# Narrow cross attentions: reciprocal moved ahead of the second maxima, and three steps of TensorE reordered

**Profile.** The page is one execution under the profiler, slowest core; times in us unless marked ns, Lnnn a source line. Parts: engine busy times, 40 slices in busy tenths (PEclk is TensorE's granted clock), DMA queues, the critical chain, the costliest instruction groups (busy, mean ns, idle before and its releaser), DMA issues. The chain is left out here.

```text
span 2680.7 us, 52921 instructions
## 1 busy us (share of the span) xinstructions
PE 1979.7 (74%) x17188; PEld 1291.8 (48%) x17188; DVE 1676.9 (63%) x4320; ACT 941.6 (35%) x1961; POOL 1005.6 (38%) x1781
## 2 busy tenths in 40 slices
PE   3888867739998677777757889887676222699856
PEld 1555544436665344444446566676443111466632
DVE  2666657754445566566523799637676766588659
ACT  0343323322221344444433444440232333355421
POOL 3334321020000377777853344462210445344310
PEclk9999978859999799999979799998788555699959
DMA  4000000000000010001000000000000000000000
GB/s 125 2 0 0 1 1 1 0 0 1 0 0 28 1 26 19 18 18 26 19 18 2 11 0 0 1 0 31 1 0 0 0 0 0 1 1 0 1 4 28
DMA packets 23690, 25.94 MB, mean 10 GB/s; under 512 B 4704, under 2 KB 19488, under 8 KB 23456
## 3 DMA queue, kind: packets, MB, share of 16 engines
q1 hardware_dynamic: 23584, 24.58, 3.6%
HBM read 13.04 MB, written 2.10 MB: 6 GB/s over the span
## 5 line engine op out<-in xcount | busy, mean ns | idle before, releaser
L980 DVE TENSOR_REDUCE negmax<-bank 128x2 f32<-128x512 f32 x256 | 164.4, 685 | 98.2 <-PE bank L1207 97.9
L1916 POOL TENSOR_TENSOR E<-E,recips 128x512 f32<-128x512 f32 x128 | 134.0, 1047 | 236.9 <-DVE recips L1875 236.7
L1068 POOL TENSOR_TENSOR prob<-prob 128x256 f32<-128x256 f32 x256 | 180.2, 739 | 0.0
L378 POOL TENSOR_SCALAR_AFFINE_SELECT prob<-prob 128x256 f32<-128x256 f32 x256 | 99.8, 408 | 205.9 <-ACT prob L419 205.9
L1128 ACT ACTIVATE prob<-bank 128x512 f32<-128x512 f32 x256 | 132.2, 602 | 118.0 <-PE bank L1230 118.0
L306 DVE TENSOR_REDUCE negmax<-bank 128x2 f32<-128x512 f32 (+1 forms) x192 | 123.7, 686 | 74.7 <-PE bank L480 74.7
L2059 PE MATMUL bank<-KX,xT 128*128 128x512 f32 x256 | 146.7, 658 | 19.7 <-ACT KX L1970 15.6
L160 POOL TENSOR_SCALAR veps<-mv 128x2 f32<-128x2 f32 x160 | 35.6, 222 | 322.2 <-DVE mv L191 319.7
L419 ACT ACTIVATE prob<-bank 128x384 f32<-128x384 f32 x256 | 106.3, 496 | 140.6 <-PE bank L506 140.6
L1062 POOL TENSOR_SCALAR_AFFINE_SELECT prob<-prob 128x256 f32<-128x256 f32 x256 | 99.2, 416 | 126.0 <-ACT prob L1128 121.8
L162 POOL TENSOR_TENSOR rstd<-veps,minus_half 128x2 f32<-128x2 f32 x192 | 137.3, 715 | 16.0
(11 more groups left out here) (345 smaller groups left out, 5272.1 us busy)
## 6 DMA issues: line engine op xcount, KB each, us to landing
shared<-recips SPq DMA_DIRECT2D x64, 128.0 KB, 3.2
out_x<-X SPq DMA_DIRECT2D x16, 128.0 KB, 1.8
row_tile<-in_rows SPq DMA_DIRECT2D x1, 1792.0 KB, 13.7
weights_first<-in_L_w SPq DMA_DIRECT2D x3, 512.0 KB, 5.7
sums<-Oraw SPq DMA_DIRECT2D x64, 16.0 KB, 1.7
ctxT<-in_ctxT SPq DMA_DIRECT2D x2, 256.0 KB, 9.3
weights_first<-in_L_w SPq DMA_DIRECT2D x2, 256.0 KB, 4.7
weights_second<-in_L_w SPq DMA_DIRECT2D x2, 256.0 KB, 3.2
```

The source lines that it names most:

```text
L378: pool.affine_select(out=b[:, 0:3:2, :], in_=b[:, 0:3:2, :], compare_op=ALU.is_ge, fill=0.0, base=0, pattern=[[0, 2], [1, P]], channel_mul ...
L980: dve.tensor_reduce(negmax[:, qt, :].rearrange("p (g j) -> p g j", g=G)[:, g0:g0 + 2, 2 * jp + odd], two_groups(bank), AX_X, ALU.max, nega ...
L1068: pool.tensor_tensor(out=exps[:, 0:T], in0=exps[:, 0:T], in1=exps[:, T:2 * T], op=ALU.add).then_inc(s.summed, 1)
L1916: pool.tensor_tensor(out=by_head(E[u]), in0=by_head(E[u]), in1=recips[u][:, :].unsqueeze(2).to_broadcast([P, HU, TC]), op=ALU.mult).then_i ...
```

**Starting point.**

| what | before |
|---|---|
| median of 3 runs | 2684.54 us (2682.8 to 2686.41) |
| the profiled execution: its time, its span | 2682.75 us, 2680.7 us |
| busy share of the span: PE, DVE, ACT, POOL | 74%, 63%, 35%, 38% |
| span of the maxima of both attentions (L648) | from 386.8 us to 2053.7 us |
| stretch 400 to 540 us (first attention), granted clock | 0.84 to 480 us, 0.89 behind |
| one batch in that stretch, from the first maxima's products on PE to the next | 9.9 us |
| keys and values projected on PE, start to the start of what follows | 0.64 us |
| values to the next products on PE (PE L805 <- DVE V L640) | 27.1 us in 13 waits |

**Reference program.**

```python
def _L2_xattn_ref(x, z, Wq, Wkv, Wo):
    Q = (x @ Wq.T).reshape(B, xN, NUM_HEADS, HEAD_DIM)
    KV = (z @ Wkv.T).reshape(B, zN, 2, NUM_HEADS, HEAD_DIM)
    K = KV[:, :, 0]
    V = KV[:, :, 1]
    attn = jnp.einsum('bqhd,bkhd->bhqk', Q, K) * SCALE
    attn = jax.nn.softmax(attn, axis=-1)
    O = jnp.einsum('bhqk,bkhd->bqhd', attn, V).reshape(B, xN, DIM)
    return O @ Wo.T

x = x + _L2_xattn_ref(_layernorm(x, axis=-1), ctx_512, ...)
```

**Change tried.** On DVE the reciprocal and the multiplication of batch n - 1 move ahead of the second maxima of batch n + 1. On PE the keys and values of batch n + 1 are projected ahead of the queries of batch n + 2. The output projection of batch n - 1 stands at the end of step n; before, it stood near the start of step n + 1. The order of uses of the bank FC changes with it. The programs of ScalarE and GpSimd stay as they are.

```diff
-    fc = bank_order([("out", -2), ("x", 2), ("q", 2)], first=[("x", 0), ("q", 0), ("x", 1), ("q", 1)])
+    fc = bank_order([("x", 2), ("q", 2), ("out", -1)], first=[("x", 0), ("q", 0), ("x", 1), ("q", 1)])
...
                 if has(n, -2):
                     final(n - 2)
                 steps[0]()
+                if has(n, -1):
+                    normalise(n - 1, 1 - p)
                 if nx:
                     maxima(n + 1, 1)
                     spread(n + 1)
-                if has(n, -1):
-                    normalise(n - 1, 1 - p)
-                if nx:
                     keys_values(n + 1, 1 - p)
                 steps[1]()
...
             def body(n, p):
                 if has(n, 1):
                     maxima(n + 1, 0, 1 - p)
-                if has(n, -2):
-                    out(n - 2, p)
                 if has(n, -1):
                     pe.wait_ge(s.b_free, fb("kv", n - 1) + 1)
                     numerators(n - 1, 1 - p)
...
                 scores(n, p)
+                if has(n, 1):
+                    project_kv(n + 1, 1 - p)
                 if has(n, 2):
                     project_q(n + 2, p)
                 if has(n, 1):
-                    project_kv(n + 1, 1 - p)
                     shift(n + 1)
+                if has(n, -1):
+                    out(n - 1, 1 - p)

             def epilogue():
-                out(B - 2, 0)
                 pe.wait_ge(s.b_free, fb("kv", B - 1) + 1)
                 numerators(B - 1, 1)
                 denominators(B - 1, 1)
```

**After the run.**

| | before | changed |
|---|---|---|
| median | 2683.67 us (2681.84 to 2686.41) | 2710.99 us (2708.78 to 2712.28) |
| span of the profiled execution | 2680.7 us | 2706.8 us |

A forecast was written before the change was run, and what follows sets the result against it. The prediction took the loop through DVE, PE, the query projection and ScalarE's query copy to bound a batch: 10.2 us against 9.9. Over 26 batches, 26 x 0.3 is 8 us more, giving 2693 us, range 2680 to 2702.

The forecast's parts named there:

- The shape of the new loop: Both attentions: query copy and last exponentials enter the loop through DVE, PE and ScalarE; 10.2 us a batch against 9.9.
- DVE's shorter loop: Strongest alternative: if the query copy has slack, 9.2 us a batch, 26 x 0.7 us off, about 2666 us; faster 0.17.
- the growth of one batch at one clock, 0.3 us: Some 13 batches of each attention: loop of 10.2 us against 9.9, so 26 x 0.3 is 8 us.
- The clock may shift it a few us: Whole kernel: the clock may move the time by a few us, with no term in the sum.
- The output projection was no loss: End of PE's step: output projection waits for the query copy, sharing one bank, but ends slightly earlier, near 10.0 us.

**Why the forecast had the direction right and the size wrong.**

The main cause: moving the query projection behind the keys and values, together with moving the reciprocal ahead of the second maxima, puts ScalarE's query copy and the two exponentials behind it into the loop that sets the batch. The reciprocal delays the second maxima, the maxima delay the keys and values, and these the query projection; ScalarE runs in program order, so its third and fourth exponentials wait for the query copy (2.15 us of idling before it), and the next numerators wait for the last exponential, which ends 0.17 us before they start. With the query projection alone put back ahead of the keys and values the kernel took 2661.22 us, 21 less than before (ratio 0.9923, 0.9897 to 0.9950); with it behind them 2710.99. That loop takes 10.28 us instead of 9.9 at the same granted clock of 0.83, and with it went the batches of 8.3 us at 1.00, of which there had been six. Each of the two made about 10 of the 27 us; the rest lies in the first and last batches and outside the two attentions.

Point by point:

- *The shape of the new loop was right.* The forecast held that ScalarE's query copy and last exponentials would enter the loop, and summed numerators and denominators, reciprocal and product, second maxima, keys and values, query projection and ScalarE's 1.73 us to 10.2 us. The trace after shows 10.27 to 10.30. It was right, too, that DVE's shorter loop, put at 9.2 us, would not rule. Such a loop came only with the query projection ahead again: batches of 9.0 us at a granted clock of 0.81 and of 8.1 at 1.00.
- *The step that failed: the growth of one batch at one clock, 0.3 us, stood for all 26, and the clock was put at a few us either way.* The 9.9 us were read from one batch at a granted clock of 0.83, its numerators and denominators mostly at 1.2 GHz (3.4 us). Mostly after every four such batches came one at 1.00, whose products took 1.87 us and which lasted 8.3 us; the sum had no term for the loss of these. The first thirteen batches of either attention, from reciprocal to reciprocal, took 123.3 and 122.6 us before, 9.46 each; after, 133.5 and 134.1 us, 10.29 each. So the batch grew by 0.83 us, not by 0.3, and 26 x 0.83 = 21.7 us.
- *What the 0.83 us consist of.* About 0.38 a batch, 10 us in all, is the longer loop at equal clock (9.9 to 10.28). About 1.6 us for each of the six batches at the full clock, 10 us, went because behind the first batch (8.86 us) none of the changed kernel's 26 is a fast one; the rest, some 2 us, lies mostly in its next ones (10.80 and 11.19 us, and 11.22 in the second attention). That a loop longer by as much loses the fast batches without any change of order is shown by the kernel before with a copy that nobody reads ahead of each reciprocal: its batches became 10.28 us at 0.83 in the first attention and 10.2 in the second, five of the six fast ones went, and 26 batches took 17.8 us more in its profile (2696.76 us, 14.7 more, as the stages outside the attentions took less). It is no rule for every longer loop: with reciprocal and keys and values moved and the output projection left in place, batches of 11.7 us at 0.67 to 0.75 come with ones of 10.7 at 0.84. Why the clock falls in a batch was not settled. Here it fell when TensorE, after idling about 2.1 us for the values, had started numerators and denominators back to back (1.00 from 485.40 to 486.37 us, 0.54 in the 3.36 us after). The Trainium skill, "TensorE: Matmul & The Clock Gate", Part 1, says that "the default state is throttled, and activity releases the throttle"; a fall while TensorE is busy without a gap (3.36 of 3.36 us) is not what one reads out of that sentence, and the rows decide.
- *"The clock may shift it a few us"* named the right thing and made it too small: it was about half of the 21.7 us. That the direction came out is not luck, as the loop did grow; but by this division the longer loop alone made 10 us.
- *The output projection was no loss.* The forecast saw it wait for the query copy (it does, 0.45 us) and end too early to bind, and so it was. With reciprocal and keys and values moved and the output projection left in its old place the kernel took 2736.94 us (ratio 1.0201), so moving it gives 26 us back. With the reciprocal alone moved the kernel took 2674.21 us (0.9961); the output projection moved beside it gives 13 us more.
- *Neither move costs by itself anything near this.* Keys and values first, alone: 2687.29 us (1.0016, 1.0000 to 1.0032). Reciprocal first, alone: 0.4% faster (0.9961, 0.9947 to 0.9975). Together, with the output projection left in place, they lose 53 us. With keys and values moved alone the exponentials end 1.16 us before the numerators; the reciprocal and its product, 2.14 us ahead of the second maxima, use up more than that.
- *ScalarE's order carries most of it.* With all four exponentials ahead of the query copy, and nothing else of the changed kernel touched, the time fell to 2687.89 us (1.0021, 1.0001 to 1.0041), 23 us less. Its profiled span is 22.4 us shorter, 17.2 of them in the two attentions, loop and clock together. There the numerators start 0.34 us behind the first maxima's products with no wait, and these come behind the output projection, which waits for the query copy.

What stays open: 6.3 us of the profiled span lie in the stages between the two attentions, which the change does not touch. 4.8 of them stand in one stretch at the start of the next layer's self attention, with as many instructions but a granted clock of 0.55 instead of 0.66. Of the eight kernels' profiles one more has them as long, 1361.5 us with reciprocal and keys and values moved and the output projection left in place; the other six have 1355.1 to 1357.6, 1355.2 with nothing but ScalarE's order altered in the changed kernel. No run isolated it, so whether it comes from the change is not shown.

**What to carry to other kernels.**

When a step of one engine is moved later, follow its result through every other engine's program order: whatever stands behind its consumer there waits as well, even if its own inputs are ready. Two moves that are free or good alone can lose together when both draw on the same slack, so measure them apart. And read the period of a loop over many turns beside the granted clock, not from one turn: a turn at 0.83 and one at 1.00 differed here by 1.6 us of 9.9.

**Not expected of the hardware.**

Successive batches with the same instructions ran at two speeds in a nearly regular pattern, 9.9 us at a granted clock of 0.83 and 8.3 us at 1.00, mostly by the clock of the numerators and denominators. A copy on another engine that lengthened the batch by 0.38 us was enough to end the pattern and hold 25 of 26 batches at 0.83; a shorter loop gave 9.0 and 8.1 us in turns in the second attention. So the loss from 0.4 us of waiting in this loop was about doubled by TensorE's clock, 9.9 us to 17.8 over 26 batches.
